# Cross-attention and an eight-expert layer on one core: pads set tile by tile, a rotated expert loop, the last result stored by ScalarE

## The chip, the cores and the metric

The kernel runs on one core of a Trainium2 chip. The metric is the device time of one execution in microseconds (us); the median of three executions is 511.98 us.

## The reference

Four sequences of 512 tokens, width 512, float32. First an attention-like product: the normalised tokens and a context are rounded to blocks of 8-bit floats and multiplied, and the product is added to the tokens. Then a layer of eight experts, two per token:

```python
x = x + xattn(layernorm(x), ctx)             # both sides quantised per block, one matmul per sequence
z = layernorm(x)
probs = softmax(z @ Wr)                      # 8 experts
topk_w, topk_idx = top_k(probs, 2); topk_w /= sum(topk_w)
for i in range(8):
    w_i = sum(topk_w * (topk_idx == i))
    output += w_i * ((silu(z @ Wg[i]) * (z @ Wu[i])) @ Wd[i])    # Wg, Wu, Wd: 512 x 512 each
x = x + output
```

## The kernel before

**Attention stage (to about 150 us).** TensorE turns context and tokens and multiplies; VectorE and ScalarE normalise, quantise and choose the experts. GpSimd writes every token's row, with its layer-norm scale and shift, twice (once for each chosen expert) into a DRAM tensor `grouped`, in which each expert has a region of its own; an indirect DMA (`scatter`, L448) does that. Behind an expert's last row, 128 rows of zeros are written (a pad, `pad_expert`, L311), so that its last tile reads no leftover rows.

**Expert stage.** It works through tiles of 128 grouped rows, expert after expert; in these runs there are 36 tiles, numbered 0 to 35 here. Tiles 0 and 1 belong to expert 0, are loaded before all tokens are placed, and are written out by hand (`EARLY = 2`). For the others each engine runs a loop of the same tiles. For tile t:

- SP loads its rows (`load_rows`, L372, 260 KB) and stores the result tile (256 KB) into a DRAM tensor `results`.
- ScalarE normalises the rows (`normalise_rows`, L604), TensorE turns them (`turn_rows`, L1337), ScalarE copies the high part of a two-part float (`high_rows`), VectorE subtracts for the low part (`low_rows`).
- TensorE makes gate and up (`gate_up`, L1354: 24 matmuls), ScalarE applies Silu, VectorE multiplies (`gate`), TensorE turns the hidden rows (`turn_hid`), ScalarE and VectorE split them again (`high_hid`, `low_hid`), TensorE makes the down product (`down`, 12 matmuls), ScalarE copies it to `yt` (`result`).

TensorE's loop body before the change is `gate_up(t)`, `turn_rows(t + 1)`, `down(t - 1)`, `turn_hid(t)`. As the number of tiles depends on the data, the loop over the tiles is written as one branch with a loop of 2^b tiles for each of four bits of the count, and then a loop of the tiles that are always there (`tiles_of`, L302); each engine first reads the count from a table in its memory (`tile_numbers`, L290). Each engine's queue runs in the order written; semaphores tie them together. TensorE waits in `gate_up` until all three weight matrices of the tile's expert are split (`w_ready`).

**Weights.** GpSimd loads the 1 MB matrices into two stages `wraw` and splits each into a high and a low part (`split_weights`, L432) in one of two slots `wsplit`; expert e uses slot e mod 2, so expert 2 waits until expert 0's last tile is done (`tiles_done`, L492). Expert 1's three splits come ahead of GpSimd's loop (L476 to L487), behind three pads (L472). SP sets the five other pads between the loads of tile 2 and tile 3 and then waits for all eight (L380 to L386).

**The end.** Each token has a low and a high result row (by the number of its experts). When enough result tiles are stored (`yt_stored`, waited for per pair of token tiles, L518 to L524), GpSimd fetches the rows of 128 tokens with an indirect DMA. The high rows of all tokens that chose the last expert lie in the last tiles. VectorE mixes 12 of the 16 token tiles with two weighted additions each (L1211 to L1228), waiting for both fetches of a pair; TensorE mixes the other four. SP stores the 12, ScalarE the four.

Of the kernel before, what the change touches and what calls it, by code (L numbers as in the profile page):

```python
# [15 lines left out]
P = 128  # L16
# [70 lines left out]
def xattn_moe(nc, x, ctx_in, Wr, Wg, Wu, Wd, out):  # L87
    with ExitStack() as ctx:
# [161 lines left out]
        counts_done, first_padded = sem("counts_done"), sem("first_padded")  # L250
# [39 lines left out]
        def tile_numbers(eng):  # L290
# [8 lines left out]
            first = [begin(b, EARLY) for b in range(BITS + 1)]  # L299
            return tiles_, first, [begin(b, EARLY - 1) for b in range(BITS + 1)]  # L300
# [17 lines left out]
        def _(sp):  # L318
# [43 lines left out]

            sp.wait_ge(table_ready, 1)
            expert_ = sp.value_load(tab[0:1, T_WREADY + EARLY:T_WREADY + EARLY + 1], min_val=1, max_val=E)
            first_pad = sp.value_load(tab[0:1, ds(expert_ + (T_PAD - 1), 1)], min_val=0, max_val=ZROW - P)
            sp.dma_start(grouped[ds(first_pad, P), :], zero[:, :]).then_inc(first_padded, 16)
            numbers = tile_numbers(sp)
# [12 lines left out]
            sp.wait_ge(rows_ready, 2)  # L380
            load_rows(2)
            for e in range(PADS_BY_SP):
                pad_expert(sp, e)
            sp.wait_ge(padded, 16 * (PADS_BY_SP + 1))
            sp.wait_ge(padded_pool, 16 * (E - PADS_BY_SP))
            sp.wait_ge(results_cleared, 16)  # L386
# [14 lines left out]
            store_result(table_value(sp, T_LAST + 1, NFULL - 1, NTILE - 1))  # L401
# [7 lines left out]
        def _(pool):  # L409
# [68 lines left out]
            load_weights(1, 0, 0)  # L478
            wait_alone(pool, w_ready, 1)
# [48 lines left out]
        def _(act):  # L528
# [236 lines left out]
            def always(first, before_):  # L765
                with act.Fori(0, NFULL - EARLY) as i:
# [13 lines left out]
        def _(dve):  # L780
# [370 lines left out]
            def result_rows():  # L1151
# [9 lines left out]

                m.link(V.tensor_reduce(m_all[:, :], lg_all[:, :, :], AX_X, ALU.max))
# [23 lines left out]
            low_hid(0)  # L1186
            low_weights(2, 1, w_ready)
            gate(1)
            result_rows()

# [4 lines left out]

            low_hid(1)
            low_rows(2)
            mix_weights()

            def always(first, before_):  # L1200
# [5 lines left out]
                with dve.Fori(2, NFULL - EARLY) as i:  # L1206
                    tile(first + i, before_ + i)

            tiles_of(dve, tile, always, *tile_numbers(dve))
# [22 lines left out]
        def _(pe):  # L1232
# [121 lines left out]
            def gate_up(t):  # L1354
                slot_ = expert_of(t)
                ready = pe.value_load(tab[0:1, ds(T_WREADY + t, 1)], min_val=1, max_val=E)
# [143 lines left out]
            numbers = tile_numbers(pe)  # L1500
# [55 lines left out]
```

## Time and profile before

| what | value |
|---|---|
| runs | 511.98, 517.61, 511.26 us; median 511.98 |
| profiled execution | 514.91 us, its span 513.0 us, mean granted clock 0.971 |
| busy: TensorE, ScalarE, VectorE, GpSimd | 460.3 (90%), 306.4 (60%), 237.1 (46%), 232.6 us (45%) |
| chain that ended last | PE 72%, DVE 16%, DMA 6% |
| ScalarE, one instruction | normalise 0.82, copy of the high part 0.60, Silu 0.60, table load 1.28 us |
| VectorE, one instruction | low part 0.69, gate 0.69, mixing 0.74 us |
| ScalarE, Silu of tile 1 | 154.29 to 154.89 us |
| VectorE, low part of expert 0's third matrix | 152.06 to 154.34 us |
| DMA engines, 494.2 to 511 us | 1.00 busy, 373 GB/s |

The span runs from the first to the last instruction of the profiled execution, and all times of the rows count from its start. PE is TensorE, DVE VectorE, ACT ScalarE, POOL GpSimd; SP issues most DMAs, and "SPq" is a DMA issue or register work on its queue. A row of the timeline gives start, duration, engine, line of the program, operation, output and input, the number of instructions and, in brackets, the idle time before them with what ended it. The profile's line L1350 holds all matmuls of the experts: 24 in a row with `rT` are gate and up, 12 with `hT` are a down product. q0 is GpSimd's DMA queue, q1 SP's.

### The profile page before, as it was taken

Reading aid. Unit: us, or ns where it says so; the run is one execution under the profiler, and the core shown is the slowest. Engines: PE = TensorE matmul, PEld = TensorE weight load, DVE = VectorE, ACT = ScalarE, POOL = GpSimd, SP = SyncE. Lnnn points to the kernel's source line nnn. Section 1 sums busy time; section 2 is a strip of 40 time slices with the busy share of each in tenths; the row PEclk is TensorE's granted clock in tenths of the full one; section 3 lists DMA queues with packets and bytes.
Section 4 is the critical chain, followed back from the end, with each engine's and each line's share of the span. In section 5 each row is a group of like instructions: output and inputs, shape, how many; then the busy total and the mean of one; then the engine's idle time right before and its main releaser. Section 6 shows DMA issues by size and latency. Waiting matters only on the chain.

```text
span 513.0 us, 8552 instructions
## 1 busy us (share of the span) xinstructions
PE 460.3 (90%) x2153; PEld 349.8 (68%) x2154; DVE 237.1 (46%) x446; ACT 306.4 (60%) x513; POOL 232.6 (45%) x152
## 2 busy tenths in 40 slices
PE   1079997999996799999999999999999999999991
PEld 1054655557675688788888888888888888888740
DVE  6999999896975221252212212222122221222257
ACT  1597999884524266476574665756657557466510
POOL 1100000756762690691780880385484078633252
PEclk9999999997989799999999999999999999999996
DMA  8719400405567563164254353146146223764469
GB/s 285 289 69 380 167 0 2 166 2 215 201 230 242 182 217 140 51 220 144 71 195 144 107 180 123 62 145 223 53 144 214 62 74 112 209 178 140 128 235 338
DMA packets 32835, 81.31 MB, mean 158 GB/s; under 512 B 3825, under 2 KB 3825, under 8 KB 32817
## 3 DMA queue, kind: packets, MB, share of 16 engines
q0 software_dynamic: 11888, 42.88, 24.4%
q1 hardware_dynamic: 20352, 37.17, 21.5%
q10 hardware_dynamic: 576, 1.05, 0.5%
q8 instruction: 8, 0.13, 0.1%
q14 instruction: 11, 0.08, 0.0%
HBM read 51.81 MB, written 29.28 MB: 158 GB/s over the span
## 4 chain that ended last, share of the span: by engine, by line
PE 72%; DVE 16%; DMA 6%; issue 2%; ACT 1%; SPq 1%; POOLq 1%; POOL 0%; DVEq 0%; ACTq 0%
PE ps L1350 56%; PE ps L1283 6%; PE ps L1340 3%; PE ps L1382 3%; PE ps L1310 2%; DMA rows<-grouped 2%; DVE stats L872 2%; DVE xn L841 1%; DMA x<-in_x_dram 1%; DVE xn L843 1%; DVE cmaxp L819 1%; DMA first_slot<-results,yrow_i 1%; DMA grouped<-zero 1%; DVE x L891 1%; DVE x L1212 1%
## 5 line engine op out<-in xcount | busy, mean ns | idle before, releaser
L1350 PE MATMUL ps<-wsplit,rT 128*128 (+1 forms) x864 | 213.0, 402 | 3.3 <-issue 2.8
L1350 PEld LDWEIGHTS ps<-wsplit,rT 128*128 128x128 f32 x864 | 161.4, 190 | 40.1 <-issue 3.4
L1350 PE MATMUL ps<-wsplit,hT 128*128 (+1 forms) x432 | 110.8, 406 | 2.2 <-DVE hT L967 1.6
L439 POOL TENSOR_TENSOR wsplit<-wraw,wsplit 128x2048 fp32r<-128x2048 f32 x22 | 101.4, 4609 | 1.8
L1350 PEld LDWEIGHTS ps<-wsplit,hT 128*128 128x128 f32 x432 | 79.6, 191 | 19.0 <-issue 2.6
L437 POOL TENSOR_SCALAR wsplit<-wraw 128x2048 fp32r<-128x2048 f32 x22 | 42.2, 1919 | 110.1 <-PE ps L1350 96.1
L963 DVE TENSOR_TENSOR hid<-ps,sg 128x512 f32<-128x512 f32 x36 | 24.9, 692 | 145.3 <-PE ps L1350 137.3
L627 ACT ACTIVATE yt<-ps 128x512 f32<-128x512 f32 x36 | 21.6, 599 | 87.7 <-PE ps L1350 87.7
L455 POOL DMA_INDIRECT grouped<-x,slot_i x32 | 34.9, 1090 | 85.6 <-DVE x L906 76.2
L967 DVE TENSOR_TENSOR hT<-ps,hT 128x512 fp32r<-128x512 f32 x36 | 24.9, 692 | 92.8 <-ACT hT L620 92.8
L1283 PE MATMUL ps<-cT,xT 128*128 128x512 f32 x128 | 62.8, 638 | 0.9 <-ACT xT L589 0.9
L611 ACT ACTIVATE rT<-ps 128x512 fp32r<-128x512 f32 x37 | 22.1, 598 | 44.4 <-PE ps L1340 44.4
L616 ACT ACT_TABLE_LOAD x35 | 44.9, 1283 | 0.6
L1283 PEld LDWEIGHTS ps<-cT,xT 128*128 128x128 f32 x128 | 25.0, 205 | 28.0 <-issue 26.4
L606 ACT ACT_TABLE_LOAD x34 | 43.6, 1283 | 0.6
L606 ACT ACTIVATE rown<-rows 128x512 f32<-128x512 f32 x37 | 30.2, 817 | 9.4 <-DMA rows<-grouped 9.0
L957 DVE TENSOR_TENSOR rT<-ps,rT 128x512 fp32r<-128x512 f32 x37 | 25.6, 691 | 11.2 <-ACT rT L611 11.2
L616 ACT ACTIVATE sg<-ps 128x512 f32<-128x512 f32 x36 | 21.5, 598 | 8.2 <-PE ps L1350 7.8
L513 POOL DMA_INDIRECT first_slot<-results,yrow_i x16 | 15.6, 975 | 22.2 <-DMA results<-yt 18.6
L1340 PE MATMUL ps<-ident,rown 128*128 128x128 f32 x148 | 22.3, 273 | 3.5 <-ACT rown L606 3.5
L1340 PEld LDWEIGHTS ps<-ident,rown 128*128 128x128 f32 x148 | 18.2, 140 | 8.9 <-ACT rown L606 4.2
L1382 PE MATMUL ps<-ident,hid 128*128 128x128 f32 x144 | 21.6, 272 | 0.3 <-DVE hid L963 0.3
(187 smaller groups left out, 494.6 us busy)
## 6 DMA issues: line engine op xcount, KB each, us to landing
rows<-grouped SPq DMA_DIRECT2D x37, 260.0 KB, 2.7
results<-yt SPq DMA_DIRECT2D x36, 256.0 KB, 2.0
wraw<-in_L_ffn_Wg_dram POOLq DMA_DIRECT2D x8, 1024.0 KB, 5.9
wraw<-in_L_ffn_Wu_dram POOLq DMA_DIRECT2D x8, 1024.0 KB, 5.8
wraw<-in_L_ffn_Wd_dram POOLq DMA_DIRECT2D x8, 1024.0 KB, 5.8
x<-in_x_dram SPq DMA_DIRECT2D x8, 512.0 KB, 9.6
results<-zero SPq DMA_DIRECT2D x1, 3840.0 KB, 15.2
out_dram<-x SPq DMA_DIRECT2D x12, 256.0 KB, 4.1
```

The lines of the kernel that those rows point to most:

```text
L437: nc.gpsimd.tensor_scalar(high, wraw[:, stage, :, :], 1.0, 1.0, ALU.mult, ALU.mult).then_inc(w_split, 1)
L439: nc.gpsimd.tensor_tensor(low, wraw[:, stage, :, :], high.bitcast(F32), ALU.subtract).then_inc((w_split, w_first_two, w_ready)[m], 1)
L455: nc.gpsimd.indirect_dma_start(grouped[:, :], bass.IndirectOffsetOnAxis(ap=slot_i[:, c, t:t + 1], axis=0), x1[:, t, :], None).then_inc(sca ...
L606: nc.scalar.activation(rown[:, :], rows[:, 0:D], ACT.Identity, bias=rows[:, C_NMR:C_NMR + 1], scale=rows[:, C_RSTD:C_RSTD + 1]).then_inc(r ...
L616: nc.scalar.activation(sg[:, :], ps_g[:, :], ACT.Silu).then_inc(silu_done, 1)
L957: V.tensor_tensor(rT[:, 1, :, :], ps_rT[:, :].rearrange("p (k c) -> p k c", c=P), rT[:, 0, :, :].bitcast(F32), ALU.subtract).then_inc(rT_l ...
L963: V.tensor_tensor(hid[:, :], ps_u[:, :], sg[:, :], ALU.mult).then_inc(hid_ready, 1)
L967: V.tensor_tensor(hT[:, 1, :, :], ps_hT[:, :].rearrange("p (k c) -> p k c", c=P), hT[:, 0, :, :].bitcast(F32), ALU.subtract).then_inc(hT_l ...
L1283: last = nc.tensor.matmul(ps_at[j % 2][:, :], xT[:, j, k, :], cT[:, b % 2, k, :], start=(k == 0), stop=(k == KC - 1))
L1340: last = nc.tensor.transpose(ps_rT[:, k * P:(k + 1) * P], rown[:, k * P:(k + 1) * P], ident[:, :])
L1350: last = nc.tensor.matmul(bank[:, :], xT_[:, xp, k, :], w(wp, k), start=(k == 0 and xp + wp == 0), stop=(k == KC - 1 and xp == 1))
L1382: last = nc.tensor.transpose(ps_hT[:, k * P:(k + 1) * P], hid[:, k * P:(k + 1) * P], ident[:, :])
```

## The change

- **SP** sets the pad of tile 2's expert and loads tile 2; then it sets the pad of tile 3's expert and loads tile 3, waiting for this pad alone; then come its five pads, the store of tile 0's result, the read of the tile count, the wait for all pads, and its loop, which starts with tile 4's rows.
- **GpSimd** loads expert 1's first matrix as soon as tile 2's rows are normalised, sets its three pads when tile 3's rows have landed, and then loads the second matrix.
- **ScalarE** takes the exponential (for the mixing weights) and the normalising of tile 2's rows ahead of the read of the tile count, and tile 2's high part ahead of tile 0's result.
- **VectorE** takes the three operations ahead of the exponential before the third weight's low part, and tile 2's low part and the mixing weights before tile 1's hidden low part.
- **TensorE** turns tile 2's rows between the two halves of tile 0's down product and runs tile 2's `gate_up` by itself, its table reads taken earlier. The loop body is rotated: `turn_rows`, `down`, `turn_hid` of one tile and then `gate_up` of the next.
- **All** loops start one tile later; tile 2 is written out by hand on each engine.
- **The end:** ScalarE issues the store of the last result; the high rows are fetched with a wait for each token tile of its own, not for each pair.

```diff
-            first = [begin(b, EARLY) for b in range(BITS + 1)]
-            return tiles_, first, [begin(b, EARLY - 1) for b in range(BITS + 1)]
+            first = [begin(b, EARLY + 1) for b in range(BITS + 1)]
+            return tiles_, first, [begin(b, EARLY) for b in range(BITS + 1)]
...
# SP
+            def pad_tile(t, done):
+                expert_ = sp.value_load(tab[0:1, T_WREADY + t:T_WREADY + t + 1], min_val=1, max_val=E)
+                pad = sp.value_load(tab[0:1, ds(expert_ + (T_PAD - 1), 1)], min_val=0, max_val=ZROW - P)
+                sp.dma_start(grouped[ds(pad, P), :], zero[:, :]).then_inc(done, 16)
...
             sp.wait_ge(table_ready, 1)
-            expert_ = ...
-            first_pad = ...
-            sp.dma_start(grouped[ds(first_pad, P), :], zero[:, :]).then_inc(first_padded, 16)
-            numbers = tile_numbers(sp)
+            pad_tile(EARLY, first_padded)
...
-            sp.wait_ge(rows_ready, 2)
-            load_rows(2)
+            sp.wait_ge(rows_ready, EARLY)
+            load_rows(EARLY)
+            pad_tile(EARLY + 1, second_padded)
+            sp.wait_ge(results_cleared, 16)
+            sp.wait_ge(second_padded, 16)
+            sp.wait_ge(rows_ready, EARLY + 1)
+            load_rows(EARLY + 1)
             for e in range(PADS_BY_SP):
                 pad_expert(sp, e)
+            store_result(0)
+            numbers = tile_numbers(sp)
             sp.wait_ge(padded, 16 * (PADS_BY_SP + 1))
             sp.wait_ge(padded_pool, 16 * (E - PADS_BY_SP))
-            sp.wait_ge(results_cleared, 16)
...
-                with sp.Fori(0, NFULL - EARLY) as i:
+                with sp.Fori(0, NFULL - EARLY - 1) as i:
                     rows_and_result(first + i, before_ + i)
...
             store_result(table_value(sp, T_LAST, NFULL - 2, NTILE - 2))
-            store_result(table_value(sp, T_LAST + 1, NFULL - 1, NTILE - 1))
...
# GpSimd
-            pool.wait_ge(rows_loaded, 16 * (EARLY + 1))
-            for e in range(PADS_BY_SP, E):
-                pad_expert(pool, e, padded_pool)
             pool.wait_ge(rows_ready, EARLY + 1)
             wait_alone(pool, w_first_two, 1)
             load_weights(1, 0, 0)
+            pool.wait_ge(rows_loaded, 16 * (EARLY + 2))
+            for e in range(PADS_BY_SP, E):
+                pad_expert(pool, e, padded_pool)
             wait_alone(pool, w_ready, 1)
             load_weights(1, 1, 1)
...
-                    tiles = table_value(pool, T_ROWS + NT * which + PAIR * g + PAIR - 1, 1)
-                    wait_alone(pool, yt_stored, tiles * 16)
-                    for i in range(PAIR * g, PAIR * g + PAIR):
-                        fetch(i, which, buf(i), fetched[g])
+                    step = 1 if which else PAIR
+                    for i in range(PAIR * g, PAIR * g + PAIR, step):
+                        tiles = table_value(pool, T_ROWS + NT * which + i + step - 1, 1)
+                        wait_alone(pool, yt_stored, tiles * 16)
+                        for j in range(i, i + step):
+                            fetch(j, which, buf(j), fetched[g])
...
# ScalarE
             silu(1)
+            act.wait_ge(exp_in, 1)
+            nc.scalar.activation(expo2, expo, ACT.Exp).then_inc(exp_done, 1)
+            normalise_rows(2)
             act.wait_ge(table_ready, 1)
             numbers = tile_numbers(act)
+            high_rows(2)
             result(0, True)
             high_hid(1)
-            normalise_rows(2)
-            high_rows(2)
-            act.wait_ge(exp_in, 1)
-            nc.scalar.activation(expo2, expo, ACT.Exp).then_inc(exp_done, 1)
...
+            tile(EARLY, EARLY - 1)
             tiles_of(act, tile, always, *numbers)
-            result(table_value(act, T_LAST + 1, NFULL - 1, NTILE - 1))
+            last_tile = table_value(act, T_LAST + 1, NFULL - 1, NTILE - 1)
+            result(last_tile)
+            act.wait_ge(yt_ready, last_tile + 1)
+            act.dma_start(results[ds(last_tile * P, P), :], yt[:, :]).then_inc(yt_stored, 16)
...
# VectorE
             low_hid(0)
+            exponents()
             low_weights(2, 1, w_ready)
             gate(1)
             result_rows()
+            low_rows(2)
+            mix_weights()
+            low_hid(1)
...
-            low_hid(1)
-            low_rows(2)
-            mix_weights()
...
+            tile(EARLY, EARLY - 1)
             tiles_of(dve, tile, always, *tile_numbers(dve))
...
# TensorE
             numbers = tile_numbers(pe)
+            weights_ = weights_of(EARLY)
...
-            products(ps_y, hT, first_weights(2)).then_inc(tiles_done, 1)
+            products(ps_y, hT, first_weights(2), 0, KC // 2 - 1)
+            turn_rows(EARLY).then_inc(rT_formed, 1)
+            products(ps_y, hT, first_weights(2), KC // 2, KC - 1).then_inc(tiles_done, 1)
             turn_hid(1)
-            turn_rows(2).then_inc(rT_formed, 1)
-            def tile(t, p):
-                gate_up(t)
+            gate_up(EARLY, *weights_)
+            def finish(t, p):
                 turn_rows(t + 1).then_inc(rT_formed, 1)
                 down(p)
                 turn_hid(t)
+            def next_tile(t, p):
+                finish(p, p - 1)
+                gate_up(t, *weights_of(t))
...
-            tiles_of(pe, tile, always, *numbers)
-            down(table_value(pe, T_LAST + 1, NFULL - 1, NTILE - 1))
+            tiles_of(pe, next_tile, always, *numbers)
+            last_tile = table_value(pe, T_LAST + 1, NFULL - 1, NTILE - 1)
+            finish(last_tile, table_value(pe, T_LAST, NFULL - 2, NTILE - 2))
+            down(last_tile)
```

## Rows read from the trace of the kernel before

**Rows 1.** Windows: us, busy us by engine, PEclk, DMA share, GB/s

```profile
199.25:476.00 276.75, 276.67 (x1316) 225.44 (x1315) 67.19 (x103) 169.92 (x210) 149.24 (x72) 1.00 0.42 135
```

**Rows 2.** Timeline of PE: start, us, line, operation, count, [idle, releaser]

```profile
156.92 3.04 PE L1350 MATMUL ps<-wsplit,hT 128*128 128x512 f32 x12
...
165.31 7.39 PE L1350 MATMUL ps<-wsplit,rT 128*128 x24 [2.82 <-issue]
175.96 4.60 PE L1350 MATMUL ps<-wsplit,hT 128*128 x12 [0.50 <-issue]
...
186.43 0.60 PE L1340 MATMUL ps<-ident,rown 128*128 128x128 f32 x4
190.01 5.83 PE L1350 MATMUL ps<-wsplit,rT 128*128 x24
199.26 5.83 PE L1350 MATMUL ps<-wsplit,rT 128*128 x24
...
208.84 0.50 PE L1350 MATMUL ps<-wsplit,rT 128*128 x1
```

**Rows 3.** Chain that ended last, 149 to 174 us: start, us, what

```profile
149.37 0.51 SPq L364
151.29 2.35 DMA grouped<-zero
154.50 2.69 DMA rows<-grouped
...
161.94 2.95 DMA grouped<-zero
166.89 7.02 DMA rows<-grouped
```

**Rows 4.** Timeline of POOL, 162 to 209 us

```profile
162.58 0.76 POOL L430 DMA_DIRECT2D wraw<-in_L_ffn_Wg_dram  x1
...
170.15 1.91 POOL L437 TENSOR_SCALAR wsplit<-wraw 128x2048 fp32r<-128x2048 f32 x1 [6.05 <-DMA wraw<-in_L_ffn_Wg_dram]
...
188.15 4.62 POOL L439 TENSOR_TENSOR wsplit<-wraw,wsplit 128x2048 fp32r<-128x2048 f32 x1
193.36 0.79 POOL L430 DMA_DIRECT2D wraw<-in_L_ffn_Wu_dram  x1 [0.59 <-POOL wsplit L439]
208.71 1.91 POOL L437 TENSOR_SCALAR wsplit<-wraw 128x2048 fp32r<-128x2048 f32 x1 [14.55 <-PE ps L1350]
```

**Rows 5.** Timeline of SP, at 194 us and at the end

```profile
193.99 0.36 SPq L374 DMA_DIRECT2D rows<-grouped  x1
...
492.69 18.18 SPq L405 DMA_DIRECT2D out_dram<-x  x12
```

**Rows 6.** DMA issues, 193 to 194 us: count, KB, us to landing

```profile
rows<-grouped SPq DMA_DIRECT2D x1, 260.0 KB, 5.2
```

**Rows 7.** DMA queues, 166 to 170 us: packets, MB, share

```profile
q0 software_dynamic: 392, 1.54, 101.6%
```

**Rows 8.** Timeline of DVE, first and last of 15 linked operations

```profile
164.78 0.29 DVE L1168 TENSOR_REDUCE small<-cxq 128x16 f32<-128x128 f32 x1 [0.93 <-ACT cxq L755]
...
168.60 0.17 DVE L1183 TENSOR_TENSOR wmix<-small 128x16 f32<-128x16 f32 x1
```

**Rows 9.** Windows: two stretches behind or inside idle time of PE

```profile
166.00:169.00 3.00, 3.00 (x9) 2.35 (x8) 2.40 (x12) 0.05 (x1) 0.00 (x0) 0.50 1.02 386
...
486.70:488.40 1.70, 0.05 (x2) 0.05 (x1) 0.89 (x2) 0.78 (x2) 0.00 (x0) 1.00 0.23 89
```

**Rows 10.** Chain that ended last, 492 to 504 us

```profile
492.30 3.58 DMA results<-yt
...
498.10 5.60 DMA first_slot<-results,yrow_i
```

**Rows 11.** Timeline of POOL, first fetch behind the last stored result

```profile
496.69 1.10 POOL L513 DMA_INDIRECT first_slot<-results,yrow_i  x1 [1.79 <-DMA results<-yt]
```

**Rows 12.** Timeline of DVE, where its last run of mixing begins

```profile
503.79 0.75 DVE L1212 SCALAR_TENSOR_TENSOR x<-first_slot,wmix,x 128x512 f32<-128x512 f32 x1 [0.48 <-DMA first_slot<-results,yrow_i]
```

More of the change, by code:

```diff
@@ L249, in xattn_moe @@
         early_cleared, early_shift = sem("early_cleared"), sem("early_shift")
-        counts_done, first_padded = sem("counts_done"), sem("first_padded")
+        counts_done, first_padded, second_padded = sem("counts_done"), sem("first_padded"), sem("second_padded")
         padded_pool = sem("padded_pool")
@@ L361, in _ @@
             load_early_rows(1)
+            def pad_tile(t, done):
+                expert_ = sp.value_load(tab[0:1, T_WREADY + t:T_WREADY + t + 1], min_val=1, max_val=E)
+                pad = sp.value_load(tab[0:1, ds(expert_ + (T_PAD - 1), 1)], min_val=0, max_val=ZROW - P)
+                sp.dma_start(grouped[ds(pad, P), :], zero[:, :]).then_inc(done, 16)
             sp.wait_ge(table_ready, 1)
-            expert_ = sp.value_load(tab[0:1, T_WREADY + EARLY:T_WREADY + EARLY + 1], min_val=1, max_val=E)
-            first_pad = sp.value_load(tab[0:1, ds(expert_ + (T_PAD - 1), 1)], min_val=0, max_val=ZROW - P)
-            sp.dma_start(grouped[ds(first_pad, P), :], zero[:, :]).then_inc(first_padded, 16)
-            numbers = tile_numbers(sp)
+            pad_tile(EARLY, first_padded)
             for parity in scattered[2]:
@@ L765, in always @@
             def always(first, before_):
-                with act.Fori(0, NFULL - EARLY) as i:
+                with act.Fori(0, NFULL - EARLY - 1) as i:
                     tile(first + i, before_ + i)
+            tile(EARLY, EARLY - 1)
             tiles_of(act, tile, always, *numbers)
-            result(table_value(act, T_LAST + 1, NFULL - 1, NTILE - 1))
+            last_tile = table_value(act, T_LAST + 1, NFULL - 1, NTILE - 1)
+            result(last_tile)
+            act.wait_ge(yt_ready, last_tile + 1)
+            act.dma_start(results[ds(last_tile * P, P), :], yt[:, :]).then_inc(yt_stored, 16)
             for n, i in enumerate(MIXED_BY_PE):
@@ L1160, in result_rows, with exponents @@
                 m.link(V.tensor_copy(yrow_i[:, :, :], small[:, 0:2, :].rearrange("p a t -> p t a")))
+            def exponents():
                 m.link(V.tensor_reduce(m_all[:, :], lg_all[:, :, :], AX_X, ALU.max))
@@ L1205, in always @@
                 weight_diagonals()
-                with dve.Fori(2, NFULL - EARLY) as i:
+                with dve.Fori(2, NFULL - EARLY - 1) as i:
                     tile(first + i, before_ + i)
+            tile(EARLY, EARLY - 1)
             tiles_of(dve, tile, always, *tile_numbers(dve))
@@ L1352, in products, with weights_of, gate_up @@
                 return last
-            def gate_up(t):
-                slot_ = expert_of(t)
-                ready = pe.value_load(tab[0:1, ds(T_WREADY + t, 1)], min_val=1, max_val=E)
+            def weights_of(t):
+                return expert_of(t), pe.value_load(tab[0:1, ds(T_WREADY + t, 1)], min_val=1, max_val=E)
+            def gate_up(t, slot_, ready):
                 pe.wait_ge(w_ready, ready)
@@ L1513, in tile @@
                 turn_hid(t)
+            def next_tile(t, p):
+                finish(p, p - 1)
+                gate_up(t, *weights_of(t))
             def always(first, before_):
-                with pe.Fori(0, NFULL - EARLY) as i:
-                    tile(first + i, before_ + i)
-            tiles_of(pe, tile, always, *numbers)
-            down(table_value(pe, T_LAST + 1, NFULL - 1, NTILE - 1))
+                with pe.Fori(0, NFULL - EARLY - 1) as i:
+                    next_tile(first + i, before_ + i)
+            tiles_of(pe, next_tile, always, *numbers)
+            last_tile = table_value(pe, T_LAST + 1, NFULL - 1, NTILE - 1)
+            finish(last_tile, table_value(pe, T_LAST, NFULL - 2, NTILE - 2))
+            down(last_tile)
             pe.wait_ge(diag_ready, 2 * len(MIXED_BY_PE))
```

## The prediction

> **What bounds the kernel now.** I first read the chain of waits: nearly three quarters of it is TensorE, and from the seventh tile on it is one unbroken run of matmuls. The windows confirm it: between 199.25 and 476 us TensorE is busy for 276.67 of 276.75 us at full granted clock [rows 1]. A tile takes 9.25 us there (190.01 to 199.26), and no edit takes a matmul away. So only the two ends can move: the start of the expert stage and the last mixing.
>
> The timeline of TensorE shows the start [rows 2]. From the first down product (156.92) to the gate matmuls of tile 4 (190.01) 33.1 us pass. The work is two periods (18.5 us) and, as from 186.43 to 190.01, 3.6 us of down product and turns: 22.1 us. 11.0 us are lost: 2.82 us of idle time in front of tile 2's gate matmuls, further gaps ahead of and behind the turn of tile 3, and 24 and 12 matmuls that took 7.39 and 4.60 us in place of 5.83 and about 3.04. The chain over this stretch names the cause [rows 3]: tile 3's rows are loaded only after the last pad has landed (161.94 + 2.95 = 164.89), and the load takes 7.02 us.
>
> **The next limit** is easy to miss. GpSimd's split at 208.71 waits for TensorE [rows 4]: it is expert 2's, which overwrites expert 0's weights as soon as expert 0's last tile is done. The down product that just ended is tile 4's, so expert 0 has five tiles, and tile 5, now at 199.26 [rows 2], is the first that needs expert 1. Expert 1's third split ends at 188.15 + 4.62 = 192.8 [rows 4]. That slack, 6.5 us, is less than the 11.0 us lost.
>
> **The change, part by part.**
>
> *Tile 2.* Its rows still land at 154.50 + 2.69 = 157.2 [rows 3]. ScalarE's exponential (a table load of 1.28 us and 0.31 us) now follows the second Silu and is over at about 156.5, under the load; the normalised rows are there at 158.0. TensorE turns them in the middle of the down product (156.92 + 1.4 = 158.4 at the earliest), so no gap. ScalarE now reads the tile count between the two: at most 2.0 us, since on SP the same read fits between a pad's issue (151.29 + 0.36) and its landing, 2.35 us behind the issue [rows 3]; I take 1.0, so it ends with the turn at about 159.0. High part 0.60, low part 0.69, and the gate matmuls of tile 2 can start at 160.5 in place of 165.31, at 161.5 with the longer read. The branches that were ahead of them now lie behind 24 queued matmuls; uncovered they cost at most the 2.82 us.
> VectorE's three exponent operations, 0.3 us each, go ahead of its split of the third weight, which ends at 155.3 in place of 154.3, ahead of its use at 156.92. The mix weights, 15 operations from 164.78 to 168.77 [rows 8], now stand before the low part of tile 1's hidden rows: 160.4 + 4.0 + 0.7 = 165.1. The down product that needs it comes at 166.5, so they cost nothing; if that cover goes, it is 1.4 us later.
>
> *Rows of tile 3.* SP sets one pad, not eight, ahead of them. Two table reads and an issue are 1.92 us (149.37 to 151.29), the landing 2.35, and from landing to the next load's issue 0.86 us [rows 3]: 154.50 + 0.36 + 1.92 + 2.35 + 0.86 = 160.0. But GpSimd now starts expert 1's first load (1 MB) as soon as tile 2's rows are normalised, about 158.5, not behind its pads at 162.58 [rows 4]. What a rows load behind such a load costs is shown twice: SP issued one at 193.99 [rows 5], 0.63 us behind the weights of 193.36 [rows 4], and it took 5.2 us [rows 6], to land 5.8 us after the weights' issue; and the 7.02 us behind two of them. Bounds: 160.0 + 2.69 = 162.7 and 160.0 + 7.02 = 167.0. I take 158.5 + 6.1 = 164.6, nearest to the case with one load. From 166 to 170 us, with rows waiting in SP's queue, GpSimd's queue moved 1.54 MB and alone filled the engines [rows 7]: the rows were not given a share.
> The Trainium skill, "DMA: Bandwidth & Descriptors", section "Queues, rings and completion order", says that each DMA engine serves its queues in turn, packet by packet. By that the rows would come earlier, as in the first rival; the row just cited speaks against it.
>
> *Expert 1.* Now the order on GpSimd: load, wait for tile 3's rows (164.6), three pads, second load, splits. From tile 2's rows landing (157.2) to the operation behind the pads, 162.58, it took 5.4 us [rows 3, 4]: the second load is issued from 170.0 to 170.8. The splits start at 170.9; they took from 170.15 to 192.77 [rows 4]: 22.6 us, so 193.5. The second and third loads land at about 176 and 184, ahead of their splits (178.8 and 186.9). Expert 1 is thus 0.7 us later than now.
>
> *TensorE until then.* Gate and up of tile 2: 160.5 to 166.2; tile 3's rows, normalised at 165.5, are there. Down product, turn and the gate matmuls of tile 3 at 169.8, to 175.5. Tile 4's rows wait for all pads: last pad issue 164.6 + 4.7 = 169.3, landing 2.95, then 2.0 us of SP (164.89 to 166.89 [rows 3]), a load of 2.6 to 2.7 us, normalising 0.9: 177.8. This is a new wait of 2.3 us. Then tile 4 from 181.4 and tile 5 at 190.6; with one fall of the clock (1.6 us, below) 192.2. Both are before 193.5. So **tile 5 starts at 193.6, released by expert 1's last split, 5.7 us earlier than now**. The steady run keeps its length: the same matmuls, and before the change the loop's branch and the reads of the table already lie between matmuls without a gap [rows 1].
>
> *The end.* ScalarE stores the last tile about when SP did. SP, no longer waiting for it, sends finished output rows from about 2 us before 492.69 on [rows 5]; they share the engines with the last store, which took 3.58 us [rows 10], and free them later. The high rows are fetched per single token tile. By the reference on its inputs, 126, 236 and 358 of expert 7's tokens lie in the first 4, 7 and 11 token tiles, so tile 10 of the tokens needs three stored tiles, not four: five fetches, not six, are left behind the last store. The mixing still waits for both halves of a pair, but the half that decides is now the first fetch behind the store (496.69 [rows 11]), not the second (498.10, landing 5.60 later [rows 10]): 1.4 us earlier for VectorE's last run of mixes, from 503.79 on [rows 12]. Bounds: nothing gained (the store slower by as much), or 2.5 us with the engines freed. I take 1.3. The eight more waits on GpSimd lie under its fetches.
>
> **Sum.** 5.7 + 1.3 = 7.0 us off the profiled execution's 514.91 (span 513.0 and 1.9 around it): 507.9. The median of the runs, 511.98, is 2.9 us lower; so **505.0**.
>
> **Rivals.**
> 1. *The queues share.* Then tile 3's rows land at about 163.4 (2.69 us, and some 0.7 us once more for moving them at half rate), expert 1 is ready at 192.4, and 6.8 + 1.3 = 8.1 us are gained: 503.9. Against it: rows 6 and 7. Chance 0.13.
> 2. *The clock falls at the wait for expert 1.* TensorE stands for 1.4 to 3.0 us before tile 5. Behind the idle time ahead of tile 2 the granted clock was 0.50, that is 1.2 GHz (166 to 169 us); around 1.65 us without matmuls from 486.7 on it stayed at 1.00, 2.4 GHz [rows 9]. A fall costs 7.39 - 5.83 = 1.6 us [rows 2]: 506.6. Chance 0.20.
> 3. *The end gives nothing back,* because the last store, now beside output rows on another queue, lands later by what the earlier fetch gains: 506.3. The DMA engines are full from 494 us on. Chance 0.12.
> 4. *Slower: the rotated loop leaks.* The loop's branch now stands between the up matmuls and the turn of the next rows. If TensorE's sequencer gets there too late, each of some 33 tiles gets a gap. From 0.21 us each this eats the 7.0 us; 0.3 us each (what the kernel loses once where it passes from one loop into the next: 208.84 against 199.26 + 9.25 = 208.51 [rows 2]) gives 33 x 0.3 = 9.9 us, so 514.9. For it: the 2.82 us of issue time at the first branch. Against it: no gap today with branch and two reads at one place. Chance 0.04.
> 5. *It doesn't do what it says:* tile 3's rows come as late as now because pads and weights crowd them, at 167.0. Expert 1 is then ready at 195.9, 3.3 + 1.3 us gained: 507.4. Chance 0.06.
> The forecast has 0.45.
>
> **Range and chances.** 502 to 509: from rival 1 with the full 2.5 us at the end (502.7) to rival 5 or 2 with nothing at the end (508.7, 507.9). Faster by over 2% (10.2 us, about what a measurement of this kernel tells from no change) needs the rows at the lower bound, 162.7, and the best end: 0.07. Slower by over 2% needs a leak of more than 0.5 us per tile: 0.03. Within 2%: 0.90.
>
> **What would show it.** Tile 3's rows issued near 160 and landing with expert 1's first load near 164.6; a gap of some 2 us before the turn of tile 4; the gate matmuls of tile 5 near 193.6, right behind a split; 9.25 us a tile after that; five fetches behind the last store. Wrong if tile 5 starts without a wait, if its rows come at 163, if the period grows, or if the last store takes over 5 us.

## The result and the profile after

The changed kernel takes 509.58 us (median of 20 runs, 507.27 to 512.29); the kernel before, on the same chip, 513.60 us (20 runs, 511.26 to 517.61). The ratio, with its 95% interval, is 0.9924 [0.9906, 0.9941]: 4.0 us faster by the medians, a real gain but a small one. The forecast was 505.0 us with 502 to 509. Of what is missing, 1.6 us is the yardstick (the median of before was 511.98 us over 3 runs, 513.60 over 20), and the rest a gain of 4.0 us in place of 7.0.

The profiled execution took 509.85 us, its span is 508.6 us. Two times divide both spans into parts: the start of tile 5's gate matmuls, and the start of the copy of the last result to `yt`, in the kernel before this row of its chain:

```profile
491.53 0.61 ACT yt L627
```

| part of the span | before, us | after, us | gained |
|---|---|---|---|
| start to tile 5 | 199.26 | 193.47 | 5.79 |
| tile 5 to the last copy (start 491.53; 485.39) | 292.27 | 291.92 | 0.35 |
| last copy to the end of the span | 21.47 | 23.21 | -1.74 |
| span | 513.0 | 508.6 | 4.40 |
| around the span | 1.91 | 1.25 | 0.66 |

That is 5.06 us between the two profiled executions. Before's lies 1.31 us above the median of its runs, after's 0.27 above: 5.06 - 1.04 = 4.02 us between the medians.

**The start.** The timeline of TensorE in the changed kernel (start, us, engine, line, operation, tiles, count, idle time and its releaser) answers to [rows 2]:

```profile
160.31 5.86 PE L1368 MATMUL ps<-wsplit,rT 128*128 x24
...
170.12 5.87 PE L1368 MATMUL ps<-wsplit,rT 128*128 x24
178.70 0.88 PE L1358 MATMUL ps<-ident,rown 128*128 128x128 f32 x4 [2.71 <-ACT rown L617]
179.78 4.24 PE L1368 MATMUL ps<-wsplit,hT 128*128 x12 [0.19 <-issue]
...
184.21 5.84 PE L1368 MATMUL ps<-wsplit,rT 128*128 x24
...
193.47 5.83 PE L1368 MATMUL ps<-wsplit,rT 128*128 x24
```

Tile 2's gate matmuls now start without a wait, at 160.31 in place of 165.31. One wait is left, the 2.71 us in front of the turn of tile 4's rows. Behind it the 12 matmuls of the down product took 4.24 us, where undisturbed ones take 3.03 [rows 2]; the granted clock was 0.50, that is 1.2 GHz, from 179.78 to 182.00 us and back at 1.00 (2.4 GHz) from 182.50 on. The chain of waits (start, us, what) tells what tile 4 waits for:

```profile
158.93 5.53 DMA rows<-grouped
...
168.78 4.19 DMA grouped<-zero
175.01 2.80 DMA rows<-grouped
177.84 0.82 ACT rown L617
```

Tile 3's rows are issued at 158.93, in place of 166.89 [rows 3], and land 5.53 us later; GpSimd's last pad lands at 168.78 + 4.19 = 172.97; 2.04 us later SP issues tile 4's rows. The timeline of GpSimd shows expert 1's weights (answers to [rows 4]):

```profile
158.46 0.80 POOL L438 DMA_DIRECT2D wraw<-in_L_ffn_Wg_dram  x1 [7.50 <-ACT rown L617]
...
169.39 0.76 POOL L438 DMA_DIRECT2D wraw<-in_L_ffn_Wu_dram  x1
...
188.25 4.62 POOL L447 TENSOR_TENSOR wsplit<-wraw,wsplit 128x2048 fp32r<-128x2048 f32 x1
```

The first load now leaves at 158.46, ahead of the pads, not at 162.58. The second leaves at 169.39, and the last split ends at 188.25 + 4.62 = 192.87. TensorE reaches tile 5 at 193.47, 0.6 us later, and so doesn't wait for it.

**The steady run.** The window from 202.72 to 470 us (length, then busy us of TensorE, its weight loads, VectorE, ScalarE and GpSimd, granted clock, DMA share, GB/s) answers to [rows 1]:

```profile
202.72:470.00 267.28, 267.28 (x1272) 217.95 (x1271) 65.13 (x100) 86.74 (x145) 149.02 (x72) 1.00 0.44 138
```

TensorE is busy in all of it; no gap has come in. The row also shows something that the prediction doesn't name: ScalarE has 145 instructions here and 86.74 us, where it had 210 and 169.92 in 276.75 us [rows 1]. The two table loads of 1.28 us that stood in every tile of the kernel before are gone. TensorE sets the pace, so no time is gained by it.

**The end.** The chain from the last copy on (answers to [rows 10]; POOLq L288 is GpSimd's queue reading a value of the table into a register, `table_value`):

```profile
485.39 0.61 ACT yt L638
486.17 5.14 DMA results<-yt
491.36 0.54 issue
491.90 0.83 POOLq L288
...
495.57 5.97 DMA first_slot<-results,yrow_i
```

The last store takes 5.14 us to land, where it took 3.58. SP's timeline shows what goes beside it: the output rows start at 484.07, 2.1 us ahead of that store, where they came 0.39 us behind it [rows 5, 10].

```profile
484.07 21.98 SPq L413 DMA_DIRECT2D out_dram<-x  x12
```

And GpSimd's timeline shows gaps between the five fetches behind the store (in brackets, idle us ahead of each), where two fetches of a pair stood 0.30 us apart in the kernel before, as in the first row here:

```profile
498.10 0.95 POOL L513 DMA_INDIRECT first_slot<-results,yrow_i  x1 [0.30 <-issue]
```

```profile
492.12 0.95 POOL L521 DMA_INDIRECT first_slot<-results,yrow_i  x1 [2.54 <-DMA results<-yt]
493.84 1.43 POOL L521 DMA_INDIRECT first_slot<-results,yrow_i  x1 [0.78 <-issue]
495.57 1.02 POOL L521 DMA_INDIRECT first_slot<-results,yrow_i  x1 [0.30 <-issue]
496.89 0.94 POOL L521 DMA_INDIRECT first_slot<-results,yrow_i  x1 [0.31 <-issue]
498.56 1.20 POOL L521 DMA_INDIRECT first_slot<-results,yrow_i  x1 [0.72 <-issue]
```

The DMA engines have room at the end now. From 13.6 us behind the last copy on, for some 6 us, they were 0.93 busy in the kernel before and are 0.78 busy in the changed one (before, then after; columns as for the steady run):

```profile
505.10:511.00 5.90, 0.00 (x0) 0.00 (x0) 5.40 (x9) 0.00 (x0) 0.00 (x0) 0.50 0.93 362
```

```profile
499.00:505.00 6.00, 0.00 (x0) 0.00 (x0) 3.37 (x6) 0.00 (x0) 0.76 (x1) 0.57 0.78 301
```

### The profile page after: what moved, and what is told of

Read it like the earlier page. It is cut to its first block, busy times and chain, and to the rows that moved or that the text cites. A ratio compares the mean times of both kernels' runs of the same rounds, so it can differ in the third digit from the quotient of the medians.

```text
span 508.6 us, 8511 instructions
## 1 busy us (share of the span) xinstructions
PE 458.3 (90%) x2153; PEld 348.7 (69%) x2154; DVE 236.8 (47%) x446; ACT 217.1 (43%) x446; POOL 233.1 (46%) x152
## 3 DMA queue, kind: packets, MB, share of 16 engines
q10 hardware_dynamic: 720, 1.31, 0.7%
## 4 chain that ended last, share of the span: by engine, by line
PE 70%; DVE 17%; DMA 7%; issue 3%; SPq 1%; POOLq 1%; ACT 0%; DVEq 0%; POOL 0%; ACTq 0%
PE ps L1368 55%; PE ps L1301 5%; PE ps L1358 3%; PE ps L1401 3%; PE ps L1328 2%; DVE stats L888 2%; DMA grouped<-zero 2%; DMA rows<-grouped 2%; DVE xn L857 1%; DVE xmax L876 1%; DVE cmaxp L835 1%; DMA x<-in_x_dram 1%; DVE xn L859 1%; DMA first_slot<-results,yrow_i 1%; DVE x L907 1%
## 5 line engine op out<-in xcount | busy, mean ns | idle before, releaser
L631 ACT ACTIVATE hT<-ps 128x512 fp32r<-128x512 f32 x36 | 21.3, 592 | 0.4 <-PE ps L1401 0.4
L1401 PEld LDWEIGHTS ps<-ident,hid 128*128 128x128 f32 x144 | 17.8, 140 | 5.3 <-DVE hid L979 0.6
```

Source lines behind the costliest of these rows:

```text
L1401: last = nc.tensor.transpose(ps_hT[:, k * P:(k + 1) * P], hid[:, k * P:(k + 1) * P], ident[:, :])
```

## The experiments

Two things were open: what the end lost (1.7 us in place of 1.3 gained), and what bounds the start now. A ratio is to the kernel before on the same chip: 513.61 us in the first four runs, 514.01 in the next four, 513.71 in the last three; it is estimated over the runs and need not be the quotient of the two medians. The time that stands first in each result is the median of its runs, and each trace is that of one execution. "The end" is the time from the last copy to the end of the span.

**e1_sp_store**, of the changed kernel: SP stores the last result again.

```diff
+            store_result(table_value(sp, T_LAST + 1, NFULL - 1, NTILE - 1))
...
-            act.wait_ge(yt_ready, last_tile + 1)
-            act.dma_start(results[ds(last_tile * P, P), :], yt[:, :]).then_inc(yt_stored, 16)
```

> The changed kernel, but SP stores the last result again, ahead of the output rows on its own queue; the high rows are still fetched per token tile. Theory A (the last store is late because it shares the DMA engines with output rows that SP now sends ahead of it, 5.14 us to landing against 3.58 before): it lands in 3.3 to 3.8 us and the time falls by 1.5 us, to a ratio of about 0.989 to the kernel before. Theory B (the single waits open gaps between GpSimd's fetches, and these cost the end): the gaps stay, the time is that of the changed kernel, 0.992.

509.33 us, ratio 0.9903 [0.9876, 0.9929]; span 508.1. The chain has the store at its old speed, but in GpSimd's timeline gaps of 1.42, 0.45 and 0.49 us remain:

```profile
485.93 3.49 DMA results<-yt
```

```profile
490.21 0.95 POOL L522 DMA_INDIRECT first_slot<-results,yrow_i  x1 [0.85 <-DMA results<-yt]
492.58 0.94 POOL L522 DMA_INDIRECT first_slot<-results,yrow_i  x1 [1.42 <-issue]
493.97 1.31 POOL L522 DMA_INDIRECT first_slot<-results,yrow_i  x1 [0.45 <-issue]
```

The end is 22.94 us: of the 1.65 us that the store gains 0.27 is left. The chain passes the third of the five fetches, as in the changed kernel. It starts 8.81 us behind the last copy, where it was 10.18 (495.57 - 485.39), but takes 7.17 us to land, where it took 5.97.

**e2_pairs**, of the changed kernel: the high rows are fetched per pair again.

```diff
-                    step = 1 if which else PAIR
+                    step = PAIR
```

> The changed kernel, but the high rows are fetched in pairs again; ScalarE still stores the last result. Theory A: the last store still takes about 5 us; one more fetch lies behind it (+1.3 us) and the gaps of 0.72 to 1.03 us between fetches are gone (about -1.5 us): ratio 0.991 to 0.993. Theory B: 1.5 to 3 us faster than the changed kernel, ratio 0.987 to 0.989.

511.0 us, 0.9949 [0.9923, 0.9976]. The gaps are 0.30 us again, but the store beside the output rows took 5.81 us and the end 24.71:

```profile
485.58 5.81 DMA results<-yt
```

So the store through ScalarE's queue, beside the output rows, is a loss by itself (e3, below, differs in that alone). That the end is longer here than with the single waits as well (23.21 us) is not explained.

**e3_both_undone**: both edits of e1 and e2, so the new start with the old end.

```diff
+            store_result(table_value(sp, T_LAST + 1, NFULL - 1, NTILE - 1))
...
-                    step = 1 if which else PAIR
+                    step = PAIR
...
-            act.wait_ge(yt_ready, last_tile + 1)
-            act.dma_start(results[ds(last_tile * P, P), :], yt[:, :]).then_inc(yt_stored, 16)
```

> The changed kernel with the end of the kernel before: SP stores the last result, high rows in pairs. Both theories: the end is as before, 21.5 us from the last copy of a result to the end of the span (23.2 in the changed kernel), so only the 5.8 us of the start and 0.4 us where one loop passes into the next remain: ratio 0.988. If it stays at 0.992, the loss is not in these two edits but in how the earlier start meets the end.

508.2 us, 0.9885 [0.9852, 0.9917]; the store took 3.69 us, the end 22.10. The change without its two edits at the end has the lowest time of these four, clear of e2; the intervals of e1 and e4 overlap with its own.

**e4_outs_held**, of the changed kernel: SP's output rows wait until the last result has landed.

```diff
+            sp.wait_ge(yt_stored, 16 * (table_value(sp, T_LAST + 1, NFULL - 1, NTILE - 1) + 1))
```

> The changed kernel, but SP sends its first output rows only when the last result has landed. Theory A: with no output rows of SP beside it, the store through ScalarE lands in 2.5 to 3.6 us, the fetches behind it start 1.5 us or more earlier, and the time is 0.988 to 0.990, even though the output rows start later. If the queue of ScalarE itself is what is slow, it still lands after about 5 us, and the time is 0.992 or above. Theory B: 0.992.

509.52 us, 0.9912 [0.9881, 0.9944]. ScalarE's store, with no output rows beside it, is back at 3.88 us:

```profile
485.91 3.88 DMA results<-yt
```

It is the output rows that make the store late, not the queue that it is sent from. The end is 22.78 us with gaps of 0.30 to 1.30 us: what is left over e3's 22.10 may be the single waits or the output rows that start later (489.81 us); no run separates the two.

**t1_end_alone**, of the kernel before: its start, with the two edits at the end.

```diff
-            store_result(table_value(sp, T_LAST + 1, NFULL - 1, NTILE - 1))
...
+                    step = 1 if which else PAIR
...
+            act.wait_ge(yt_ready, last_tile + 1)
+            act.dma_start(results[ds(last_tile * P, P), :], yt[:, :]).then_inc(yt_stored, 16)
```

> The kernel before with the two edits of the end alone: ScalarE stores the last result, high rows are fetched singly. Theory A (the end loses by contention at the end itself, whatever the start does): the last store takes about 5 us, the stretch from the last copy of a result to the end is 23 to 23.5 us in place of 21.5, ratio 1.002 to 1.005. Rival (the earlier start is what disturbs the end): the stretch stays at 21.5 us, or falls by the 1.3 us that I forecast: ratio 0.997 to 1.000.

515.27 us, 1.0033 [1.0009, 1.0057]: slower by 1.3 us, with no part of the new start in it. Store and gaps are there as in the changed kernel:

```profile
489.18 5.37 DMA results<-yt
```

```profile
496.98 1.37 POOL L512 DMA_INDIRECT first_slot<-results,yrow_i  x1 [0.69 <-issue]
...
501.91 1.25 POOL L512 DMA_INDIRECT first_slot<-results,yrow_i  x1 [0.73 <-issue]
```

This run also has a caution. Its profiled execution (513.19 us) was the fastest of its 12 runs. Its start is the code of before, but from tile 1's gate matmuls to tile 5's it took 45.34 us, where the profile of before has 199.26 - 151.20 = 48.06: tile 3's rows landed in 4.4 us, not in 7.02, and TensorE didn't wait for them. The changed kernel's 42.65 us (193.47 - 150.82) is 5.4 us less than the one and 2.7 less than the other.

**m1_reads_ahead**, of e1: all 16 table values that the single waits need are read into registers ahead of the first high fetch.

```diff
+                    if which and g == 0:
+                        known = [table_value(pool, T_ROWS + NT + i, 1) for i in range(NT)]
...
-                        tiles = table_value(pool, T_ROWS + NT * which + i + step - 1, 1)
+                        tiles = known[i] if which else table_value(pool, T_ROWS + i + step - 1, 1)
```

> The changed kernel with SP storing the last result and single high fetches, but GpSimd reads all 16 numbers of stored tiles before the first high fetch, so that no table read stands between two fetches. Theory (the gaps of 0.45 to 1.42 us between single fetches are the table reads, which have one fetch of 0.95 us to hide under, not two): all gaps behind the last store are 0.30 us, the last fetch starts about 6 us behind the first of the last five, the time falls by 1 to 2 us against the same kernel with reads between, to a ratio of 0.986 to 0.988. Rival (the gaps are the waits, or full DMA rings): the gaps stay and the time is 0.990.

508.29 us, 0.9900 [0.9867, 0.9933]. The gaps are gone and the end is 21.56 us, 1.38 less than e1's:

```profile
493.76 0.94 POOL L522 DMA_INDIRECT first_slot<-results,yrow_i  x1 [1.45 <-DMA results<-yt]
...
496.26 0.95 POOL L522 DMA_INDIRECT first_slot<-results,yrow_i  x1 [0.30 <-issue]
...
498.77 1.02 POOL L522 DMA_INDIRECT first_slot<-results,yrow_i  x1 [0.30 <-issue]
```

So the gaps are the table reads. What that is worth in time is less sure: by the medians m1 is 5.7 us below before and e1 4.3, but their ratios (0.9900 and 0.9903) are all but the same, and m1's is not the 0.986 to 0.988 that was expected. The profiled execution of m1 (511.15 us) was the slowest of its 8 runs. And the end is no shorter than with the old pairs (21.47 us in before, 22.10 in e3, 21.70 and 21.76 in the next two runs, which have them too). The chain again passes the third of the five fetches, which took 6.35 us to land:

```profile
496.26 6.35 DMA first_slot<-results,yrow_i
```

It is not the first fetch behind the store that decides. The DMA engines are full again: from 2.5 us behind the last copy to 2 us before the end they are 0.98 busy here and 1.00 in b1, as in the kernel before (1.00), where they are 0.87 in the changed kernel. That they bound the end when full is read from these shares; no run tests it.

**s1_pads_early**, of e3: GpSimd's three pads go right behind the last scatter, and the second weights right behind tile 3's rows.

```diff
+            pool.wait_ge(table_ready, 1)
+            for e in range(PADS_BY_SP, E):
+                pad_expert(pool, e, padded_pool)
             pool.wait_ge(rows_ready, EARLY + 1)
...
             pool.wait_ge(rows_loaded, 16 * (EARLY + 2))
-            for e in range(PADS_BY_SP, E):
-                pad_expert(pool, e, padded_pool)
```

> The changed kernel with the end of the kernel before (SP stores the last result, high rows in pairs), and GpSimd sets its three pads right behind the scatter, before expert 1's first load; the second load follows as soon as tile 3's rows have landed. Theory (tile 5 is held back from two sides that lie within a microsecond of each other: TensorE's wait for tile 4's rows, which wait for all pads, with the fall of the clock behind it, and expert 1's last split): both go, tile 4's rows land by 174, no wait before their turn, expert 1 is ready near 188 and tile 5 starts near 188.6 in place of 192 to 193.5: 4 us below the same kernel without the move, ratio 0.979 to 0.982. Rival (pads cost the same wherever they stand, since they crowd tile 2's rows instead): tile 2's rows land 2 to 3 us later, tile 5 starts near 191, ratio 0.985 to 0.988.

507.14 us, 0.9867 [0.9829, 0.9905]. In the timeline of TensorE two short waits stand in place of the 2.71 us, and no matmuls behind them are slow; in GpSimd's the last split ends at 190.81:

```profile
167.69 0.66 PE L1358 MATMUL ps<-ident,rown 128*128 128x128 f32 x4 [0.91 <-ACT rown L619]
...
178.51 0.66 PE L1358 MATMUL ps<-ident,rown 128*128 128x128 f32 x4 [0.42 <-ACT rown L619]
...
192.09 5.83 PE L1368 MATMUL ps<-wsplit,rT 128*128 x24
```

```profile
186.21 4.60 POOL L448 TENSOR_TENSOR wsplit<-wraw,wsplit 128x2048 fp32r<-128x2048 f32 x1
```

The chain shows that tile 4 still waits for a pad, now SP's last one:

```profile
166.42 4.13 DMA grouped<-zero
...
172.52 5.10 DMA rows<-grouped
```

Tile 4's rows are issued 21.07 us behind tile 1's gate matmuls, in e3 23.68, so GpSimd's pads did hold them up. But they took 5.10 us to land, not 2.75, and tile 3's took 7.0, not 5.63. Tile 4's rows are down at 26.17, in e3 at 26.43. Tile 5 comes 40.64 us behind tile 1 (e3: 42.30), and most of that gain is the clock: with two short waits in place of one of 2.46 us (e3) the 12 matmuls behind take 3.05 us, in e3 4.47. The ratio lies where the rival had it, but tile 2's rows, which the rival had late, were not (2.7 us to land; 2.6 in e3). The intervals of the two ratios, s1's and e3's, overlap.

**s2_weights_late**, of s1: the second weights are held until two tiles are done.

```diff
+            pool.wait_ge(tiles_done, 2)
             wait_alone(pool, w_ready, 1)
```

> As the kernel with the early pads, but the second load of expert 1 waits for tile 1's down product, so that it is issued near 169.6, as in the changed kernel. Theory: without the wait for tile 4's rows TensorE stands before tile 5 until expert 1's last split, near 193: no gain over the kernel with late pads, ratio 0.988. Rival (the wait for tile 4's rows with the clock is the only bound, the weights are never waited for): tile 5 starts near 189, ratio 0.980.

510.32 us, 0.9956 [0.9924, 0.9989]. That is slower than both forecasts. The profiled execution (507.25 us) was the fastest of its 12 runs, so it doesn't show where the other 3 us go. Still both limits show in it: tile 4's rows 2.39 us late (they took 4.7 us to land), and for the first time a wait for expert 1's last split.

```profile
176.28 0.66 PE L1359 MATMUL ps<-ident,rown 128*128 128x128 f32 x4 [2.39 <-ACT rown L620]
...
192.10 5.86 PE L1369 MATMUL ps<-wsplit,rT 128*128 x24 [0.68 <-POOL wsplit L448]
```

With tile 4 no earlier, the load that was held brings expert 1 to the line.

**q1_third_pad**, of e3: a single pad for tile 4's expert too, and tile 4's rows ahead of SP's other pads; SP's loop begins one tile later.

```diff
+            pad_tile(EARLY + 2, third_padded)
+            store_result(0)
+            sp.wait_ge(third_padded, 16)
+            sp.wait_ge(rows_ready, EARLY + 2)
+            load_rows(EARLY + 2)
+            sp.wait_ge(rows_loaded, 16 * (EARLY + 3))
...
-            store_result(0)
-            numbers = tile_numbers(sp)
+            store_result(1)
+            numbers = tile_numbers(sp, 1)
```

> The changed kernel with the end of the kernel before, and SP also sets a pad for tile 4's expert alone and loads tile 4's rows behind it, ahead of its five other pads (its loop starts one tile later). GpSimd's order is that of the changed kernel. Theory (two bounds lie next to each other): TensorE's wait of 2 to 3 us before the turn of tile 4's rows goes and the clock stays up, but TensorE then stands before tile 5 until expert 1's last split, some 42 us behind tile 1's gate matmuls (42.65 in the changed kernel): no gain, ratio 0.987 to 0.990. Rival (only tile 4's rows and the clock held tile 5 back): tile 5 comes 38 us behind tile 1's, ratio 0.980.

509.44 us, 0.9912 [0.9879, 0.9945], no faster than e3. Tile 4 no longer waits, and TensorE now stands in front of tile 5, as the forecast had it for the changed kernel itself:

```profile
193.59 7.41 PE L1374 MATMUL ps<-wsplit,rT 128*128 x24 [1.82 <-POOL wsplit L455]
```

1.82 us for the third split, and then 24 matmuls in 7.41 us in place of 5.83. Tile 5 comes 41.69 us behind tile 1 (e3: 42.30). The two limits lie within a microsecond of each other: take one away and the other costs nearly as much.

**q2_third_and_early**: q1's third pad, s1's early pads and m1's end together, each with the diff shown above; in short:

```diff
+            pad_tile(EARLY + 2, third_padded)
...
+            pool.wait_ge(table_ready, 1)
+            for e in range(PADS_BY_SP, E):
+                pad_expert(pool, e, padded_pool)
...
+                        tiles = known[i] if which else table_value(pool, T_ROWS + i + step - 1, 1)
```

> Both sides loosened: the single pad for tile 4's expert as above, and GpSimd's pads ahead of expert 1's first load with the second load right behind tile 3's rows; at the end SP stores the last result and GpSimd reads its 16 numbers ahead of single high fetches. Theory: no wait of more than 1 us before tile 5, which comes 38 to 39 us behind tile 1's gate matmuls; the end takes 21.6 us; ratio 0.977 to 0.982. Rival (SP's five pads, now behind tile 4's rows, make tile 5's rows late, since they share the engines with expert 1's loads): a new wait of 2 us or more before the turn of tile 5's rows, ratio 0.985.

511.16 us, 0.9927 [0.9900, 0.9953]. The rival came true, at more than its price: a wait of 4.64 us stands in front of the turn of tile 5's rows:

```profile
189.96 1.11 PE L1367 MATMUL ps<-ident,rown 128*128 128x128 f32 x4 [4.64 <-ACT rown L628]
```

SP's five pads and the load of tile 5's rows, now behind tile 4's, are late: the last of these pads lands at 177.82 + 5.32 = 183.14, the rows at 185.10 + 3.97 = 189.07.

**b1_best_of_both**: s1's start and m1's end; q2 without its third pad.

```diff
...
-            pad_tile(EARLY + 2, third_padded)
...
```

> The early pads of GpSimd with the second load right behind tile 3's rows, and the end with the last result stored by SP and the reads ahead of single high fetches. Theory: the start as with the early pads (tile 5 40.6 us behind tile 1), the end 21.6 us: ratio 0.984 to 0.988, faster than the changed kernel by 2 to 4 us. Rival (the two don't add, since the end is set by the full DMA engines): as the early pads alone, 0.987, or the changed kernel's 0.992.

506.34 us (6 runs), 0.9841 [0.9812, 0.9870]. No wait in front of TensorE's work from tile 1 to tile 5 is over 0.51 us, and the last split ends 0.9 us ahead of tile 5:

```profile
190.88 5.83 PE L1370 MATMUL ps<-wsplit,rT 128*128 x24
```

```profile
185.34 4.62 POOL L448 TENSOR_TENSOR wsplit<-wraw,wsplit 128x2048 fp32r<-128x2048 f32 x1
```

Tile 5 is 39.50 us behind tile 1, the end is 21.7 us. It beats both kernels, and the changed one by 3 us. The end is no shorter than s1's 21.70 with pairs, and the start is s1's code: it came 1.1 us sooner as the rows of tiles 3 and 4 took 5.8 and 2.6 us to land, not 7.0 and 5.1. So nothing here shows that b1 is faster than s1.

## Why the prediction was wrong

**Right: tile 2.** Forecast at 160.5, measured 160.31. The exponential, the table read on ScalarE and the branches on TensorE cost nothing that shows.

**Right: tile 3's rows.** Issued at 158.93 (160.0 forecast), down at 164.46 (164.6). The load was issued 1.1 us sooner than forecast and took 0.9 longer; the forecast had counted from the weights' issue, and that held. That the load behind one set of weights is nearest to the case with one load [rows 6] held here; over the runs it is not that sure (below). By the Trainium skill, "DMA: Bandwidth & Descriptors", section "Queues, rings and completion order", the queues are served in turn; between 160 and 164 us the trace (queue: packets, MB, share of 16 engines) agrees in part, where the row cited in the prediction [rows 7] had shown no share at all:

```profile
q0 software_dynamic: 166, 0.68, 66.0%
q1 hardware_dynamic: 141, 0.27, 25.7%
```

Counted in the profile's packets the two queues were nearly even (166 and 141), but SP's are half as large. So SP's queue got a quarter of the engines' time, not half, and the load took 5.53 us, not 2.69.

**Right in size, in part by luck, and wrong in the releaser: tile 5.** The forecast had tile 5 "at 193.6, released by expert 1's last split", and TensorE there at 192.2. It came at 193.47, released by TensorE itself. Tile 4's rows were 0.9 us later than forecast (turn at 178.70, not 177.8), as the last pad took 4.19 us to land, not 2.95; and the one fall of the clock came there, as counted. The split ended at 192.87, not 193.5. The two limits lay 0.6 us apart; in q1 and s2 it is the split that releases tile 5. That makes rival 2, the clock that falls at the wait for expert 1, a thing of q1 (7.41 us) and not of the changed kernel. The gain of the step was forecast at 5.7 us; by the spans it is 5.79, by the medians of e3, where only the start is new, 513.61 - 508.2 = 5.4.

Rivals 1 and 5 needed tile 3's rows at about 163.4 or at 167.0; they were down at 164.46. Rival 1's price was wrong as well: in e4 and m1 the rows did land early, in 3.62 and 3.32 us, but GpSimd's last pad then took 5.86 and 6.08 us to land, and tile 5 came 42.77 and 43.97 us behind tile 1, no sooner than in the changed kernel (42.65).

**Right: the steady run.** Rival 4, the rotated loop that leaks, is out: 267.28 of 267.28 us busy.

**Wrong: the end.** This is the step that failed: "Bounds: nothing gained (the store slower by as much), or 2.5 us with the engines freed. I take 1.3." Measured: 1.74 us lost, outside both bounds, 3.0 us of the 7.0 in the sum. Right was that five fetches, not six, are left behind the last store. Three things in it were wrong.
- *The store.* Rival 3 had the mechanism, but let it cost only what the earlier fetch gained. Beside output rows on SP's queue the store took 5.14, 5.81 and 5.37 us (changed kernel, e2, t1); with SP's rows behind it in the same queue 3.49 to 4.05 (before, e1, e3, s1, m1), and 3.88 through ScalarE with the rows held (e4).
- *The waits.* "The eight more waits on GpSimd lie under its fetches" is false. A wait needs a value read from the table, and with one fetch of 0.95 us between two waits, not two, the read can show as a gap of 0.45 to 1.42 us. m1, which reads ahead, has 0.30 us everywhere; its end is 1.38 us shorter than e1's, in one profile of each.
- *The fetch.* That "the half that decides is now the first fetch behind the store" is false: it was the third, in the changed kernel (495.57) as in e1, t1 and m1. It landed 16.2 us behind the last copy, with six mixes left to do; before, the second landed 12.2 us behind it, with ten left. Nor is the first fetch earlier where the store is as quick as before: it starts 5.62 us behind the last copy in m1, 5.16 in the kernel before. Even free of the late store and the gaps (m1, b1) single fetches don't shorten the end: 21.56 and 21.7 us against 21.47 to 22.10 with pairs. The prediction noted that the engines are full from 494 us on, and still paid out 1.4 us for an earlier issue. What the new end did was to leave them idle: 0.78 busy where they had been 0.93.

That the loss belongs to the two edits at the end is shown from both sides: the end's edits without the new start cost 1.3 us (t1), and the new start without them gains 5.4 (e3): 5.4 - 1.3 = 4.1 us, against the 4.0 of the changed kernel.

**Still open:** why the end with single waits was shorter than with pairs when the store was late (23.21 and 22.9 us against 24.71, one profile each), and why one and the same start differs by 2.7 us between the profiles of before and of t1; the load of tile 3's rows (7.02 and 4.4 us) is where they part, not why.

## What to carry to other kernels

Where the DMA engines are nearly full, ask of each transfer what it will run beside, not which queue is free: here a store that others wait for did better ahead of the bulk in the same queue than beside it on another. A wait for a value read from a table has the read's price, and what hid it before (two fetches) may not after (one); read such values ahead. And where two limits lie within a microsecond, one experiment on either of them can look like no gain (q1): move both (b1). And before a wait is called the cost, see what comes behind it: in s1 the gain was less in the wait than in the clock that didn't fall.

## What the runs showed of the hardware

- A 260 KB load of rows that alone lands in 2.6 to 2.8 us took, behind the 1 MB load of weights on GpSimd's queue, 5.3 to 7.0 us in eight runs with the new start and 3.1 to 3.6 in the other three (e4, m1, s2), one profile each, with no edit that sorts them.
- TensorE's granted clock fell to 0.50 (1.2 GHz) behind waits of 1.82 us (q1: 0.50 from 194.60 to 197.60 us, 24 matmuls in 7.41 us) and 2.71 us (changed kernel: 0.50 from 179.78 to 182.00, 12 in 4.24 us). It stayed at 1.00 (2.4 GHz) behind s1's 0.91 us (168.90 to 171.90, 12 in 3.05 us).
